# Decoder layer on one core: first shift rows ahead of the third stacks, and the last query heads' upper parts on ScalarE

### Which function is being tuned?

```python
x = layernorm(x + differential_self_attention(x))       # 16 heads, two softmaxes a head
x = layernorm(x + cross_attention(x, ctx))
x = layernorm(x + (silu(gate(x)) * up(x)) -> down)

def cross_attention(x, y):
    q = ln(x @ Wq + bq) * qn_w + qn_b                   # per head of 32
    k, v = y_main @ Wk + bk, y_main @ Wv + bv           # 496 rows; k = ln(k) * kn_w + kn_b
    k_dca, v_dca = y_dca @ Wkv_dca + bkv_dca            # last 16 rows, own layernorm
    ctx = softmax(q k^T * scale) v + softmax(q k_dca^T * scale) v_dca
    return ctx @ Wo + bo
```

### What was edited?

`bias(0)` is issued ahead of `gather(2)` instead of behind it, and at an earlier key of `NEXT`, so ahead of the stores of batch 2's query heads too. For batch 3's four query heads the upper part is no longer a copy on VectorE of the normed head; ScalarE computes it with a second activation straight from the scaled head, ahead of the one that writes the normed head in place. ScalarE therefore waits for the earlier store out of the same buffer (or, for the buffer's first use, for the stores of the rows that lay there), and GpSimd's lower part waits for the normed head alone.

```diff
--- before.py
+++ after.py
@@ -444,9 +444,8 @@
         yield
         load_v(0)
         yield
+        bias(0)
         gather(2)
-        yield
-        bias(0)
         yield
         gather(3)
         bias(1)
@@ -1052,7 +1051,6 @@
                 quotient(key[1], int(key[0][1]) - 1)
             elif key[0] == "step":
                 h, c = divmod(key[1], TT)
-                middle["last_uppers"](dve, key[1])
                 if key[1] in MARKED_LATER:
                     mark_keys(MARKED_LATER[key[1]])
                 if c == 3 and 0 <= h - 5 < len(UP):
@@ -1499,18 +1497,28 @@
 
         def lower_head(pool, key):
             i = heads_at[key]
-            pool.wait_ge(head_hi, i + 1)
+            if i < NHEADS - EC:
+                pool.wait_ge(head_hi, i + 1)
+            else:
+
+                pool.wait_ge(normed_done, i + 1)
             parts = head_parts[PARTS_AT[i]]
             pool.tensor_tensor(parts[:, 1, :].bitcast(F32R), head_tile(i), parts[:, 0, :], ALU.subtract).then_inc(head_lo, 1)
 
 
         def last_norms(act, st):
             if st < EC:
-                apply_affine(act, ("q", B - 1, st), affine_last)
-
-        def last_uppers(dve, st):
-            if 1 <= st <= EC:
-                upper_head(dve, ("q", B - 1, st - 1))
+                key = ("q", B - 1, st)
+                i = heads_at[key]
+                act.wait_ge(scaled_done, i + 1)
+                former = max((n for n in range(i) if PARTS_AT[n] == PARTS_AT[i]), default=None)
+                if former is not None:
+                    parts_stored(act, former)
+                else:
+                    rows_stored(act)
+                act.activation(head_parts[PARTS_AT[i]][:, 0, :].bitcast(F32R), head_tile(i), ACT.Identity,
+                               bias=affine_last[:, 1:2], scale=affine_last[:, 0:1])
+                apply_affine(act, key, affine_last)
 
         def last_lowers(pool, st):
             if 1 <= st <= EC:
@@ -1524,7 +1532,7 @@
             nc, t, scratch, ps_s, ps_t, ps_o, ident, ones, m_hi, m_lo, masks, tally,
             {"slot_free": slot_free, "values_free": values_free, "buffer_free": buffer_free, "sums_free": sums_free,
              "taken": lambda eng, bank: mid_taken(eng, former_use(bank, len(mid_keys))), "store_last": store_last,
-             "last_norms": last_norms, "last_uppers": last_uppers, "last_lowers": last_lowers,
+             "last_norms": last_norms, "last_lowers": last_lowers,
              "heads_stored": heads_stored, "values_stored": values_stored, "rows_stored": rows_stored,
              "heads_split": lambda eng: eng.wait_ge(head_lo, NHEADS)})
         with nc.Block() as block:
@@ -1717,7 +1725,7 @@
                 load_x_rows(1)
 
                 NEXT = [("x1", 1, 0), ("wo", B - 1, TT - 1), ("k", B - 1, EC - 1), ("knorm", B - 1, EC - 1),
-                        ("v", B - 1, TT), ("q", B - 1, 2)]
+                        ("v", B - 1, TT)]
                 LOADS = {("k", 1, EC - 1): lambda: load_c(2), ("v", 1, TT): lambda: load_c(3),
                          ("turn", 0, EC - 1): lambda: load_x_rows(2), ("turn", 1, EC - 1): lambda: load_x_rows(3),
                          ("q", 0, EC - 1): lambda: load_a(2), ("q", 1, EC - 1): lambda: load_a(3)}
```

### What does the profiler show before the change?

The page is one execution under the profiler, slowest core; times in us unless marked ns, Lnnn a source line. Parts: engine busy times, 40 slices in busy tenths (PEclk is TensorE's granted clock), DMA queues, the critical chain, the costliest instruction groups (busy, mean ns, idle before and its releaser), DMA issues.

```text
span 1442.7 us, 20022 instructions
## 1 busy us (share of the span) xinstructions
PE 1326.1 (92%) x6891; PEld 769.9 (53%) x6891; DVE 948.1 (66%) x1541; ACT 781.6 (54%) x1019; POOL 783.6 (54%) x421
## 2 busy tenths in 40 slices
PE   8998988888888888889999979999999999999996
PEld 6776533333333333336787654444443578888885
DVE  7665667787877777753635768888885395444343
ACT  4221356666766666664785855677766433232331
POOL 4332357767767666753675446666667967501011
PEclk9999789999999999999999989999999999999998
DMA  7464212222222231114473686679874356010100
GB/s 273 178 224 156 86 48 64 75 85 82 80 77 68 64 107 61 53 38 161 153 249 123 198 257 184 167 216 269 235 192 146 124 177 255 1 59 1 59 30 29
DMA packets 95277, 184.07 MB, mean 128 GB/s; under 512 B 15301, under 2 KB 17733, under 8 KB 94665
## 3 DMA queue, kind: packets, MB, share of 16 engines
q1 hardware_dynamic: 95176, 182.77, 40.3%
HBM read 113.24 MB, written 68.42 MB: 126 GB/s over the span
## 4 chain that ended last, share of the span: by engine, by line
PE 34%; issue 33%; POOL 13%; DVE 12%; ACT 5%; DMA 3%; SPq 0%; POOLq 0%; DVEq 0%; ACTq 0%
PE self_ps_o L1829 7%; PE self_ps_t L91 6%; PE self_ps_s L1781 5%; DVE self_neg_max L2251 5%; POOL cross_partial L851 5%; PE self_ps_s L91 3%; PE self_ps_t L1804 3%; POOL self_partial L2123 2%; PE self_ps_t L1814 2%; ACT self_probs L1996 2%; PE self_ps_t L1818 2%; PE self_ps_o L91 2%; POOL cross_out L858 1%; POOL f_down_lo L910 1%; PE self_ps_t L1906 1%
## 5 line engine op out<-in xcount | busy, mean ns | idle before, releaser
L2251 DVE TENSOR_REDUCE self_neg_max<-self_ps_s 128x1 f32<-128x512 f32 x512 | 322.7, 682 | 114.6 <-PE self_ps_s L1781 114.5
L1996 ACT ACTIVATE self_probs<-self_ps_t 128x1024 f32<-128x1024 f32 x256 | 248.5, 1022 | 111.5 <-PE self_ps_t L1804 107.8
L2123 POOL TENSOR_TENSOR self_partial<-self_probs 128x1024 f32<-128x1024 f32 x64 | 156.8, 2469 | 154.3 <-ACT self_probs L1996 154.3
L1781 PE MATMUL self_ps_s<-self_k_stack,self_q_stack 48*128 48x512 f32 x512 | 175.7, 444 | 39.6 <-DVE self_neg_max L2251 33.0
L940 DVE TENSOR_REDUCE cross_minima<-self_ps_s 128x32 f32<-128x512 f32 x256 | 162.1, 681 | 26.6 <-PE self_ps_s L525 21.6
L1829 PE MATMUL self_ps_o<-self_probs,self_v 128*32 128x512 f32 x1024 | 139.9, 618 | 22.9 <-DVE self_first L2267 11.9
L2123 POOL TENSOR_TENSOR self_partial<-self_partial,self_probs 128x1024 f32<-128x1024 f32 x64 | 156.9, 2473 | 6.2 <-ACT self_probs L1996 5.1
L710 ACT ACTIVATE cross_probs<-self_ps_t 128x1024 f32<-128x1024 f32 x128 | 125.8, 1021 | 55.6 <-PE self_ps_t L548 53.9
L1781 PEld LDWEIGHTS self_ps_s<-self_k_stack,self_q_stack 48*128 48x128 f32 x512 | 77.1, 192 | 125.9 <-DVE self_neg_max L2251 115.2
L91 PE MATMUL self_ps_t<-f_y_hi,f_up_hi 128*128 128x512 f32 x352 | 137.4, 390 | 0.8 <-DVE f_y_lo L1006 0.5
L91 PE MATMUL self_ps_t<-f_y_lo,f_up_hi 128*128 128x512 f32 x352 | 137.0, 389 | 0.0
(11 more groups left out here) (301 smaller groups left out, 2715.6 us busy)
## 6 DMA issues: line engine op xcount, KB each, us to landing
self_q_stack<-scratch_q SPq DMA_DIRECT2D x192, 64.0 KB, 2.2
self_k_stack<-scratch_k SPq DMA_DIRECT2D x192, 64.0 KB, 2.2
cross_q_stack<-scratch_cq SPq DMA_DIRECT2D x48, 256.0 KB, 5.4
cross_k_stack<-scratch_ck SPq DMA_DIRECT2D x48, 256.0 KB, 7.5
scratch_q<-parts SPq DMA_DIRECT2D x8, 1024.0 KB, 4.0
scratch_k<-parts SPq DMA_DIRECT2D x8, 1024.0 KB, 4.0
scratch_ck<-m_parts SPq DMA_DIRECT2D x16, 512.0 KB, 3.6
scratch_cq<-m_parts SPq DMA_DIRECT2D x16, 512.0 KB, 3.1
```

What stands on the lines that cost most here:

```text
L1781: pe.matmul(bank[:, :], q_stack[rows, h % SLOTS, pair, n * P:(n + 1) * P], k_stack[rows, h % SLOTS, pair, :], start=True, stop=True).then_ ...
L1996: act.activation(probs[:, st % PB, 2 * pair:2 * pair + 2, :], slot[:, :, :], ACT.Exp, scale=SCALE).then_inc(turn_read, 1)
L2123: pool.tensor_tensor(total, former if c == 1 else total, probs[:, st % PB, heads, :], ALU.add).then_inc(added, 1)
L2251: dve.tensor_reduce(neg_max[:, h % 2, col:col + 1], bank[:, :], AX_X, ALU.max, negate=True).then_inc(scores_read, 1)
```

### How fast was the old version?

| what | value |
|---|---|
| median of 3 runs | 1444.96 us |
| the profiled execution's own time | 1444.9 us |
| its span | 1442.7 us |
| mean granted TensorE clock | 0.977 |
| busy PE / DVE / ACT / POOL | 92% / 66% / 54% / 54% |
| chain that ended last, by engine | PE 34%, issue 33%, POOL 13%, DVE 12%, ACT 5%, DMA 3% |
| HBM read, written | 113.24 MB, 68.42 MB |

### Did it help?

Run time went down by 0.72%.

The changed kernel took 1433.26 us (median of 12 runs) beside 1446.12 us for the kernel before (median of 12); the ratio is 0.9928, 95% interval 0.9903 to 0.9953. That is 10.4 us of 1446, between 6.8 and 14.0. The profiled execution took 1433.8 us with a span of 1431.5 us, 11.2 us less than the 1442.7 of before.

A forecast was written before the change was run, and what follows sets the result against it. The prediction took TensorE's 7.24 us wait at the projections/cross-attention seam, ended by late-issued shift rows, as the bound. It summed 6.5 + 2 + 3 - 1.5 = 10 us, from 1444.96 to 1435 us, range 1429.5 to 1440.5.

The forecast's parts named there:

- the terms behind the wait: After TensorE's idle before the cross-attention: 2 us from full clock, 3 from casts leaving VectorE, minus 1.5 for ScalarE's added activations.
- The wait: Seam between projections and cross-attention: TensorE's 7.24 us idle for the first shift rows goes, less perhaps 0.5; gain 6.5 us.
- 844 forecast: First shift rows, issued at 837.49, should land near 844, well before TensorE needs them at about 850.
- 2.6 forecast: Third stacks start 2.6 us later, behind the shift rows, and still land before their first use.
- The clock: Behind TensorE's idle stretch, 10 us at clock 0.50 would mostly run at full clock; VectorE paces much, so 2 us gained.
- The copies: Four casts leave VectorE, the two late ones 2.29 and 1.39 us, where its reductions are on the chain; 3 us gained.
- ScalarE's extra work: Four more activations of the 0.80 us kind ahead of each step's exponentials, partly fitting into idle time; 1.5 us lost.
- The feared wait of ScalarE for older stores: ScalarE's new writes wait for query stores in a full queue, holding the exponentials: 1447 us; no separate chance given.

### Why was the prediction right, and where its terms were off?

The forecast of 1435 us (1429.5 to 1440.5, most likely within 1%) holds the 1433.26 us measured, and the 10 us that it summed match the 10.4 us of the ratio. The main cause is the wait for the first shift rows, as forecast: these are 8 KB transfers that TensorE needs for its first shifted scores, and its wait for them fell from 7.24 to 0.64 us, 6.60 of the 11.41 us by which the seam became shorter. (The seam runs from the end of TensorE's last scores before the wait to ScalarE's first logarithm of the softmax sums: 32.07 us before, 20.66 after.) Of the terms behind the wait one was about right, one was counted in the wrong place, and one did not show; that they summed to 3.5 us where 4.81 were measured is in part luck.

- **The wait (forecast 6.5 us).** Right. TensorE's idle before the first shifted scores fell from 7.24 us to 0.64 us in the profile, and what is left waits for ScalarE. The rows were computed by 837.4 us; issued behind 1.5 MB of loads (the third stacks of queries and keys) and 2 MB of query stores they took 10.7 us from issue to landing, ahead of both 5.6 to 5.9 us, and behind the loads alone 8.7 to 8.8 us, with 2.25 us idle. They landed at about 846 us (844 forecast), still ahead of the first shifted scores. The queue did not stand waiting for them, and no wait for the third stacks, which start 4.1 us later (841.62 against 837.49; 2.6 forecast), shows behind it.
- **The clock (forecast 2 us).** This step failed as it was stated. It said that without the idle stretch TensorE would run most of the next 10 us at full clock and that this would save 2 us. The granted clock still fell to 0.52 for 6 us from 856 us on; and with the upper parts on ScalarE but the wait left in, TensorE ran 10 us at 0.50 and needed 20.20 us from its first shifted scores to the logarithm, against 20.02 in the changed kernel. Without the copies the low clock behind the wait costs next to nothing there. The clock did cost time at another place, which the forecast did not have: in the kernel before, the first sums (the matmuls whose results that logarithm takes), 20 us behind the wait, ran at the lower level, 4.17 us from their start to the logarithm against 2.85 after. Those 1.32 us are gained, but not by the early rows alone: with the rows moved alone the sums took 5.41 us in one trace and 2.84 in another.
- **The copies (forecast 3 us).** These are the upper parts of the last four query heads, written on VectorE. The size was about right. From the first shifted scores to the first sums it took 20.66 us before; with the shift rows moved alone 19.83 and 19.65 us in two traces; with the upper parts moved to ScalarE alone 17.35; with both, in the changed kernel, 17.17. So the copies on VectorE cost 2.5 to 3.3 us up to the sums. These are differences of single traces.
- **ScalarE's extra work (forecast a loss of 1.5 us).** Not seen in the seam. The first exponential did start later behind the first shifted scores, 1.83 us against 1.13 with the rows moved alone. But with the rows moved and the upper parts left on VectorE as reductions of 0.67 to 0.68 us each, the seam took 20.71 us, and with them on ScalarE, in the changed kernel, 20.66.
- **The feared wait of ScalarE for older stores** did not come: the two activations of the second query head ran at 854.81 and 855.51, with no idle time ahead of the first.

Why the copies were so long was not in the forecast. A copy takes 0.40 us beside an idle GpSimd; one that starts inside one of GpSimd's additions of 2.4 us ends just behind that addition, so that it takes 0.7 to 2.3 us by how much of it is left. Writing the same values by a reduction, still on VectorE and beside the same additions, gives 0.67 to 0.68 us each and a seam as short as the changed kernel's: 1433.01 us, ratio 0.9933 (0.9908 to 0.9959). The Trainium skill, "SBUF — State Buffer", section "Who interferes with whom", has the rule: a VectorE copy in a two-port mode and GpSimd share a pair of ports that one of them holds for a whole instruction, and `tensor_reduce` has no such mode. The traces here agree with it (2.27 us for a copy against 0.67 for a reduction, both beside GpSimd's additions).

The end follows the seam: from the first logarithm to the end of the program it is 560.6 us before and 560.3 after. The split of the gain rests on the traces; the times alone do not give it. With the rows moved alone two sets of times gave ratios of 0.9923 (0.9892 to 0.9954) and 0.9960 (0.9927 to 0.9992), so they allow the whole gain as well as half of it, and with the upper parts moved alone the ratio was 0.9987 (0.9962 to 1.0013). What stays open is which course a run of the rows-alone kernel takes: two traces of one program differ by 2.7 us in the seam, with 5.34 and 3.58 us of copies, and nearly all of that lies in the first sums, at the lower clock in one and at full clock in the other.

### What carries over to other kernels?

A transfer of a few KB that the next stage waits for belongs ahead of the bulk transfers in its queue, at the moment its values are there; here its landing took 5.6 to 5.9 us ahead of them, 8.7 behind 1.5 MB and 10.7 behind 3.5 MB. A VectorE instruction in the profile that takes a multiple of its usual time is to be laid beside GpSimd's instructions: if it ends where one of theirs ends, another form of instruction on the same engine may be as good as moving the work. And a low clock need not cost what the matmuls lose by it: here 10 us of it in place of 6 made a difference of 0.2 us while other engines set the pace; in the first sums, where ScalarE waited for TensorE, it cost 1.3 us. A run that keeps the low clock and takes another wait away tells the two apart.

### What was not expected of the hardware?

- The clock fell to its lower level without a long idle gap: in the changed kernel TensorE was busy 3.41 of 5 us from 851 to 856, its longest single gap in that time 0.98 us, and the granted clock was 0.52 in the next 6 us although TensorE was then busy throughout. The Trainium skill, "TensorE: Matmul & The Clock Gate", section "HAM oscillation — how this bites in real kernels", describes falls that follow long idle gaps between groups of matmuls; the gaps ahead of this one were short, so it does not fit that description.
- A reduction over a dimension of one element is a copy of steady length: 0.67 to 0.68 us for 128x512 beside a busy GpSimd, where `tensor_copy` took 0.71 to 2.29 us (0.40 beside an idle one).
- The same program's holds differ from run to run: 5.34 and 3.58 us of copies in two traces of one kernel. So does the clock: in the first of them the first sums ran at 0.53, in the second at 1.00.
